# Mixing and dispatch in turns with the scan, transposed Y, two-id rows and paired tokens in a two-layer language model kernel

## The chip, the cores and the metric

The kernel runs on one core of a Trainium2 chip. Its engines are TensorE (PE, with its weight loads as PEld), VectorE (DVE), ScalarE (ACT) and GpSimd (POOL); SyncE (SP) issues transfers. Each engine runs its own list of instructions in order and waits for others by semaphores. The time is that of one launch in microseconds on the device, as the median of several runs.

## What is computed

4096 tokens (16 sequences of 256), 128 features. The reference, cut:

```python
h = _L0_tok_ref(x, conv_w)                  # sum of 3 gathered rows: previous, own and next token
h = h + _L0_attn_ref(_layernorm(h), ...)    # complex linear recurrence over time
h = h + _L0_ffn_ref(_layernorm(h), ...)     # 8 experts, best 2 of each token, 512 wide
h = h + _L1_attn_ref(_layernorm(h), ...)    # softmax attention, 8 heads
h = h + _L1_ffn_ref(_layernorm(h), ...)     # 8 experts, best 2, 256 wide

# _L0_attn_ref:
W = V_scaled * (1 - alpha) + dft * alpha    # 128 x 128 complex; V from a linear solve
h = einsum(x, W); x_in = cat(h.real, h.imag) @ mix_w.T + mix_b
s_t = decay * s_(t-1) + x_in_t              # associative_scan over time
source = cat(s.real, s.imag) @ proj_w.T + proj_b
x_out = ((h * t_decay + source * forcing) @ inv(W)).real
```

## The kernel before

The tokens are 32 tiles of 128 (NT), worked in 8 chunks of 4 tiles (NC, CH; CW = 512 columns). A tile holds 128 consecutive tokens, one to a partition; a sequence is two tiles.

**Embedding and matrices.** POOL gathers each tile's three table rows into `G` (32 indirect DMAs). For a chunk PE forms the shifted sum in bank 6 with twelve float32 matmuls (shift down, shift up, and one element across tiles), DVE adds the middle row to give `h`, norms it, and PE and ACT transpose it into `xT`. Two inverses are found by Newton steps: S (for the solve, 13 steps) and B (for inv(W), 21 steps). The first 5 (ALONE) are done for both together; S's other 8 go into the embedding loop, one to a chunk; B's other 16 stand two to a chunk in the scan's loop. A step is T = A X, R = 2 I - T, X' = X R and Y' = R Y, where Y is the transpose of X and is computed by matmuls of its own (`newton_xy`, `newton_y`). Its real and imaginary parts make each product four or two matmuls of 256 columns.

**Scan.** For each chunk PE multiplies `xT` by `MT` (`mix`), DVE turns it by a table (4 operations from PSUM), adds, scans (L1123), turns it back in two products and adds (L1125 to L1129) into `state`. All eight chunks are scanned one after another. The steps of B end with `Wi`, `GH` and `cst`, which the mixing needs.

**Mixing, routing and dispatch.** Then a loop goes over the chunks: PE's product with `GH` (`mixed`) into bank 3, ACT adds `cst` and writes `OT` (L795), PE transposes (`mixed_turned`), DVE adds to `h` (L1291) and takes statistics, ACT takes the root, DVE scales (`xn`, L1060), PE transposes, ACT copies (`xnT`, and `xrow` with the bfloat16 high part), PE multiplies by the router, DVE picks the two best experts (`route_dve`, `choices`), PE counts the tokens ahead (`count_pe`), and DVE works out each token's place (`places`, `pos`). POOL scatters each tile's rows to `xbuf` in DRAM, once to each choice: `dispatch`, 8 indirect DMAs a chunk, 64 a layer. The row is 258 elements of bfloat16: high part, low part and the place in `ybuf` for the result. As that number differs by choice, POOL copies it into the row first (L596), and before the second choice waits until the first one's transfers have read the row.

**Transfers on SP.** After the gathers SP writes 16.5 MB of blank rows to each of the two layers' `xbuf` (`clear`, L349), and behind them loads the 2 MB of down weights into `stages[2]` (L424). ACT copies these to bfloat16 (`W0[2]`, L784) and DVE takes the remainder (L1133); the stages of the other two weights are loaded and split later (L820, L1318).

**FFN.** 40 slots of 256 rows: SP loads rows by a table of blocks that DVE works out once all places are known (`tables`), PE transposes and multiplies, ACT and DVE apply the gate, POOL scatters results to `ybuf` (L639). All of `xbuf` must be written first. The attention works on chunks in a loop, with the routing of layer 1 two chunks behind, and its dispatch uses the same `dispatch`. The last stage adds the results, and SP stores a chunk of `h` in rows of 512 bytes.

## Time and profile before

| | us |
|---|---|
| median of 3 runs | 982.76 (980.32 to 983.27) |
| the profiled execution | 987.43, its span 985.6 |
| mean granted clock of PE | 0.838 of full |
| PE, DVE, POOL, ACT busy | 691.9, 604.9, 497.1, 397.0 |
| embedding, with Newton steps | 46 to 107 |
| scan, with Newton steps of B | 115 to 200 |
| mixing, routing and dispatch | 208 to 330 |
| FFN 0 | 338 to 522 |
| attention, with routing 1 | 531 to 829 |
| FFN 1, last stage | 833 to 985.6 |

The shares of busy time are means over stages that are bound by different engines. The rows further down have their times in microseconds from the start of the span; those of a timeline give start, duration, engine, line, operation, what is written and read, the count, and in brackets the idle time of the engine before it and what ended it.

### The profile page before, as it was taken

The numbers are of one execution on the slowest core, as the hardware profiler recorded it, in microseconds if no ns is written. First come the engines' busy times: TensorE is split into PE (matmuls) and PEld (weight loads), VectorE is DVE, ScalarE is ACT, GpSimd is POOL, SyncE is SP. The second block draws the span as 40 slices with busy tenths as digits, with TensorE's granted clock in tenths as the row PEclk, the third lists the DMA queues.
The fourth block names the chain that finished last, engine by engine and source line by source line (L and its number), as shares of the span: only waits on it lengthen the run. The fifth ranks groups of instructions, "written<-read, shape, count | busy, mean of one in ns | idle before, by whom it ended". The sixth has DMA issues, their size and how long they took to land.

```text
span 985.6 us, 20800 instructions
## 1 busy us (share of the span) xinstructions
PE 691.9 (70%) x6032; PEld 521.1 (53%) x6033; DVE 604.9 (61%) x1615; ACT 397.0 (40%) x761; POOL 497.1 (50%) x758
## 2 busy tenths in 40 slices
PE   3999778768830299999991577878888851999810
PEld 2888555435420188888891244555454431888600
DVE  3466599837774177787674465667755523777616
ACT  1234333432231055555551255554564520555500
POOL 6784290004778357776454022264643453577750
PEclk9999899977855599999996677887787855999955
DMA  6599997040111413121113311212211001333225
GB/s 211 157 263 297 300 299 270 2 170 25 46 53 34 139 49 99 55 57 54 54 30 128 124 62 41 65 55 66 65 53 49 21 29 50 85 93 102 69 86 184
DMA packets 65335, 100.84 MB, mean 102 GB/s; under 512 B 10330, under 2 KB 45918, under 8 KB 64512
## 3 DMA queue, kind: packets, MB, share of 16 engines
q1 hardware_dynamic: 53584, 73.84, 24.6%
q0 software_dynamic: 11696, 26.32, 8.4%
q8 instruction: 28, 0.46, 0.2%
q14 instruction: 27, 0.22, 0.1%
HBM read 76.97 MB, written 59.05 MB: 138 GB/s over the span
## 4 chain that ended last, share of the span: by engine, by line
PE 55%; issue 12%; DVE 11%; POOL 10%; ACT 6%; DMA 4%; SPq 2%; DVEq 1%; POOLq 0%; ACTq 0%
PE PS L1422 44%; PE PS L1647 7%; POOL xbuf L598 5%; DVE early L1336 3%; POOL ybuf L639 2%; PE PS L1616 2%; DVE h L1275 2%; ACT xn L907 2%; DMA ybuf<-work 1%; ACT work L880 1%; PE PS L1455 1%; DVE st L1045 1%; POOL xrow L596 1%; DMA early<-xbuf 1%; ACT early L775 1%
## 5 line engine op out<-in xcount | busy, mean ns | idle before, releaser
L639 POOL DMA_INDIRECT ybuf<-work x160 | 172.0, 1075 | 113.6 <-ACT work L847 69.0
L1422 PE MATMUL PS<-work,region 128*128 128x256 bf16 (+1 forms) x1472 | 163.5, 343 | 0.0
L598 POOL DMA_INDIRECT xbuf<-xrow,pos x128 | 132.4, 1034 | 41.9 <-POOL xrow L596 21.4
L834 ACT ACTIVATE work<-PS 128x512 f32<-128x512 f32 x120 | 71.6, 597 | 167.5 <-PE PS L1422 167.5
L1422 PEld LDWEIGHTS PS<-work,region 128*128 (+1 forms) x1472 | 108.0, 109 | 30.3 <-issue 12.1
L1336 DVE TENSOR_REDUCE early<-PS 128x4 f32<-128x1024 f32 x64 | 78.2, 1222 | 72.7 <-PE PS L1422 66.4
L1250 DVE TENSOR_TENSOR work<-work,PS 128x512 f32<-128x512 f32 x120 | 82.5, 687 | 64.5 <-PE PS L1422 55.1
L1422 PE MATMUL PS<-early 128*128 128x256 f32 x416 | 105.0, 396 | 11.1 <-ACT early L768 5.8
L1647 PE MATMUL PS<-region,work 128*128 x1440 | 101.2, 220 | 5.2 <-ACT work L847 4.4
L1422 PEld LDWEIGHTS PS<-early 128*128 128x128 f32 x416 | 79.2, 197 | 32.7 <-ACT early L768 10.1
L1647 PEld LDWEIGHTS PS<-region,work 128*128 128x128 bf16 x1440 | 88.8, 98 | 12.4 <-issue 8.5
L1616 PE MATMUL PS<-idb,early 128*128 128x128 bf16 x320 | 32.1, 225 | 84.2 <-DMA early<-xbuf 49.7
L1255 DVE TENSOR_TENSOR work<-work 128x512 bf16<-128x512 f32 x120 | 87.6, 730 | 1.3 <-ACT work L838 1.2
L596 POOL COPY xrow<-cn 128x2 int32<-128x2 int32 x64 | 16.5, 258 | 134.4 <-DVE pos L1187 134.2
L1422 PE MATMUL PS<-region 48*128 48x256 f16 x512 | 67.1, 317 | 15.7 <-DVE early L1336 6.3
L880 ACT ACTIVATE work<-PS 128x1024 f32<-128x1024 f32 x64 | 65.2, 1019 | 25.6 <-PE PS L1422 25.5
L838 ACT ACTIVATE work<-work 128x512 bf16<-128x512 f32 x120 | 74.7, 623 | 0.3 <-DVE work L1250 0.3
L1236 DVE COPY work<-PS 128x512 bf16<-128x512 bf16 x80 | 33.6, 420 | 58.3 <-PE PS L1616 58.3
L1455 PE MATMUL PS<-sh_sb,xn 128*128 128x128 f32 x128 | 24.6, 325 | 62.2 <-ACT xn L907 27.9
L1616 PEld LDWEIGHTS PS<-idb,early 128*128 128x128 bf16 x320 | 21.2, 100 | 87.9 <-issue 86.2
L1422 PE MATMUL PS<-work,xT 128*128 128x256 bf16 x480 | 60.3, 277 | 0.0
L1275 DVE SCALAR_TENSOR_TENSOR h<-region,wts,h 128x128 f32<-128x128 f32 (+1 forms) x128 | 37.3, 353 | 36.3 <-SPq L411 33.1
(313 smaller groups left out, 1222.3 us busy)
## 6 DMA issues: line engine op xcount, KB each, us to landing
xbuf<-blank SPq DMA_DIRECT2D x2, 16512.0 KB, 96.4
early<-xbuf SPq DMA_DIRECT2D x80, 129.0 KB
region<-ybuf SPq DMA_DIRECT2D x32, 256.0 KB, 4.8
region<-stack_dram SPq DMA_DIRECT2D x96, 64.0 KB, 2.3
region<-w SPq DMA_DIRECT2D x2, 2048.0 KB, 45.7
stack_dram<-HL SPq DMA_DIRECT2D x16, 256.0 KB, 2.1
region<-w POOLq DMA_DIRECT2D x3, 1024.0 KB, 5.6
ybuf<-work POOLq DMA_INDIRECT x160
```

What stands on the lines that cost most here:

```text
L598: pool.indirect_dma_start(xbufs[layer], bass.IndirectOffsetOnAxis(ap=pos[:, t, k:k + 1], axis=0), xrb[:, t, :], None).then_inc(s_scat[2 if ...
L639: pool.indirect_dma_start(ybuf, bass.IndirectOffsetOnAxis(ap=dest[:, n, a:a + 1], axis=0), ysb[:, n % 4, a, :], None, bounds_check=2 * CAP ...
L834: act.activation(sg[:, j % 2, :], bank[2 * (j % 2)], ACT.Silu).then_inc(f_sg, 1)
L838: act.activation(hh[:, (j - 1) % 4, :, :].rearrange("p c n -> p (c n)"), h32[:, (j - 1) % 2, :], ACT.Copy).then_inc(f_hh, 1)
L880: act.activation(PT[:, p % 2, 4 * (p // 2):4 * (p // 2) + 4, :].rearrange("p s n -> p (s n)"), PS[:, 0:2, :].rearrange("p a n -> p (a n)") ...
L1250: dve.tensor_tensor(h32[:, j % 2, :], sg[:, j % 2, :], bank[2 * (j % 2) + 1], ALU.mult).then_inc(f_hm, 1)
L1255: dve.tensor_tensor(hl[:, (j - 1) % 4, :, :].rearrange("p c n -> p (c n)"), h32[:, (j - 1) % 2, :], hh[:, (j - 1) % 4, :, :].rearrange("p ...
L1275: last = dve.scalar_tensor_tensor(row, Y[:, k, ds(i * CH + j, 1), :].rearrange("p a f -> p (a f)"), wts[:, k, ds(i * CH + j, 1)], row, ALU ...
L1336: dve.tensor_reduce(rows_, PS[:, 2:4, :].rearrange("p a (c n) -> p a c n", c=2), AX, ALU.max, negate=True).then_inc(a_mx, 1)
L1422: return pe.matmul(o, lhsT, rhs, start=first, stop=last)
L1616: last = pe.transpose(o[:, at:at + P], xs[:, j // per, t, a * P:(a + 1) * P], idb[:, :])
L1647: last = pe.matmul(bank[6 + m][:, tw], x[:, j % 4, c, tw], w, start=(q == c == t == 0 and w is w_hi and x is hh), stop=(q == per - 1 and c ...
```

## The change

- **Turns.** AHEAD = 4 chunks are scanned first, and the first half of the fifth. Then the lists of PE, ACT and DVE are written out turn by turn, m = 0 to 8: mixing and norm of chunk m, routing and places of chunk m - 1, and between them the remaining scans, in halves (`scan_in`, `scan_out`). The scaling of the norm goes from DVE to ACT (`scaled`), with bias and scale from `scales`. The two halves of a weight split stand in turns 6 and 7.
- **Newton.** Y is no product any more: PE transposes the new X (`newton_turn`) and ACT or DVE copies it. Eight steps of B now stand in the embedding loop, and eight are left for the scans of the first four chunks.
- **Rows with two ids.** A row has 260 elements, with the first choice's id ahead and the second's behind. The first choice's scatter writes elements 0 to 257, the second's 2 to 259, each into its place; the reader takes the smaller id. The copies and the wait are gone from `dispatch`. Places are counted in words of two elements.
- **Neighbouring tokens.** A partition holds two consecutive tokens of a sequence, in two tiles. Half of the neighbour sums stay within a partition and are made by POOL (16 additions), PE's twelve shift matmuls become two of 256 columns, and `xT` is written in order of time. Rows of the output are 1024 bytes.

```diff
-ROW = 2 * P + 2
+ROW = 2 * P + 4
+SENT = 2 * P + 2
+        AHEAD = NC // 2
...
+            for c in range(NC):
+                pool.wait_ge(s_gath[c], 16 * CH)
+                g = G[:, c * CH:(c + 1) * CH, :, :].rearrange("p (b j) k f -> p j b k f", j=2)
+                pool.tensor_tensor(g[:, 1, :, 1, :], g[:, 1, :, 1, :], g[:, 0, :, 0, :], ALU.add)
+                pool.tensor_tensor(g[:, 0, :, 1, :], g[:, 0, :, 1, :], g[:, 1, :, 2, :], ALU.add).then_inc(s_in, 1)
...
-                def rows(k, first):
-                    link(pool.tensor_copy(xid[:, first:first + 2, 0], ids[:, k, first:first + 2]))
-                    for t in range(first, first + 2):
-                        pool.indirect_dma_start(xbufs[layer], bass.IndirectOffsetOnAxis(ap=pos[:, t, k:k + 1], axis=0),
-                                                xrb[:, t, :], None).then_inc(s_scat[2 if k else (t - t0) // 2], 16)
+                flat = xbufs[layer].rearrange("r (w e) -> (r w) e", e=2)
                 for k in choices:
-                    for half in range(2):
-                        if k:
-                            pool.wait_ge(s_scat[half], 16 * 2 * (r + 1))
-                        rows(k, t0 + 2 * half)
+                    for t in range(t0, t0 + CH):
+                        pool.indirect_dma_start(flat,
+                                                bass.IndirectOffsetOnAxis(ap=pos[:, t, k:k + 1], axis=0),
+                                                xra[:, t, 2 * k:2 * k + SENT], None
+                                                ).then_inc(s_scat[2 if k else (t - t0) // 2], 16)
...
+            def newton_turn(n, k):
+                m, s = mats[n], NS[n]
+                y = bank[m["banks"][2]]
+                pe.wait_ge(s["u"], k + 1)
+                pe.transpose(y[:, 0:P], re(m["X"]), IDN)
+                pe.transpose(y[:, P:256], im(m["X"]), IDN).then_inc(s["y"], 1)
...
+            act.wait_ge(s_stg[0], 16)
+            act.activation(W0[2][:, 0, :], stages[2], ACT.Copy).then_inc(s_w2, 1)
             mixed(0)
+            for m in range(NC):
+                norm_root(NC + m)
+                if m + 1 < NC:
+                    mixed(m + 1)
+                scaled(m)
+                norm_evac(NC + m, xnT[:, :], bank[4])
+                route_act(NC + m, m)
+                if m == AHEAD + 1:
+                    split_act(0)
+            split_act(1)
...
+            for i in range(AHEAD):
+                scan_in(i)
+                scan_out(i)
+            scan_in(AHEAD)
+            dve.wait_ge(s_w2, 1)
+            dve.tensor_tensor(W0[2][:, 1, :], stages[2], W0[2][:, 0, :], ALU.subtract).then_inc(s_w2, 1)
+            for m in range(NC + 1):
+                if m < NC:
+                    mixed(m)
+                if m:
+                    low_parts(m - 1, m - 1)
+                if m in (1, 3):
+                    scan_in(AHEAD + (m + 1) // 2)
+                if m == 4:
+                    scan_out(AHEAD + 2)
+                if m < NC:
+                    scales(m)
+                if m:
+                    route_dve(m - 1, m - 1)
+                    choices(m - 1)
+                if m in (0, 2):
+                    scan_out(AHEAD + m // 2)
+                if m == 4:
+                    scan_in(AHEAD + 3)
+                if m == 5:
+                    scan_out(AHEAD + 3)
+                if m == NC - 2:
+                    split_dve(0, 0, E * F0 // 2)
+                if m == NC - 1:
+                    split_dve(0, E * F0 // 2, E * F0 // 2).then_inc(s_wlo, 1)
+                if m:
+                    places(m - 1, m - 1)
...
+            for m in range(NC + 1):
+                if m in (0, 2, 3):
+                    mix(AHEAD + 1 + (m + 1) // 2)
+                if m + 1 < NC:
+                    mixed(m + 1)
+                    mixed_turned(m + 1)
+                if m < NC:
+                    norm_pe(NC + m, bank[4])
+                    route_pe(NC + m, m, 0)
+                if m:
+                    count_pe(m - 1)
```

ACT, from the last Newton step of B to the first norm (`early` holds the matrices, L784 and L836 are the copy of `stages[2]`, L795 and L823 write `OT`), before:

```order
L775 ACTIVATE early<-PS,sc_sb 128x256 [waits x_B]
L776 ACTIVATE early<-PS,sc_sb 128x128
L784 ACTIVATE region<-region 128x4096 [waits s_stg0]
L786 ACTIVATE Wi<-PS 128x256 [waits s_wi]
L788 ACTIVATE GH<-PS 128x256 [waits s_gh]
L789 ACTIVATE GH<-PS 128x128
L790 ACTIVATE cst<-PS 128x1
L795 ACTIVATE OT<-PS,cst 128x512 [waits s_ot,s_ghs]
```

and now:

```order
L765 ACTIVATE early<-PS 128x256 [waits y_B]
L808 ACTIVATE Wi<-PS 128x256 [waits s_small]
L810 ACTIVATE GH<-PS 128x256 [waits s_small]
L811 ACTIVATE GH<-PS 128x128
L812 ACTIVATE cst<-PS 128x1
L836 ACTIVATE region<-region 128x4096 [waits s_stg0,s_small_sb]
L823 ACTIVATE OT<-PS,cst 128x512 [waits s_ot]
L744 ACT_TABLE_LOAD
L744 ACTIVATE sd<-mv,epst 128x4 [waits s_mv]
```

The copy of the stage has moved from ahead of `Wi` to between `cst` and the first `OT`; both lists wait there for the same transfer.

DVE, turn m = 4 (`work` holds the scan's arrays, L1308 adds to `h`, L1154 to L1158 end chunk 6's scan, L1315 and L1317 are the scales), now:

```order
L1308 TENSOR_TENSOR h<-h,PS 128x512
L1072 BN_STATS st<-h 128x6 x4
L1077 BN_AGGR mv<-st 128x2 x4
L1184 TENSOR_TENSOR xrow<-xn,xrow 128x4x128
L1154 TENSOR_TENSOR work<-work,tabP 128x1024
L1155 TENSOR_TENSOR work<-work,tabP 128x1024
L1158 TENSOR_TENSOR region<-work 128x1024
L1315 RECIPROCAL rs<-sd 128x4
L1317 SCALAR_TENSOR_TENSOR nb<-mv,rs 128x4
L1164 COPY lg<-PS 128x32
L1168 MAX mx<-lg 128x8 x4
```

Between the low parts and the scales now stand operations that before were all done ahead of the first addition to `h`.

POOL, the first chunk's dispatch, before:

```order
L596 COPY xrow<-cn 128x2 [waits pool_chain,s_lo,s_pos,s_c2,s_zero0]
L598 DMA xbuf<-xrow,pos 32768x258 [waits pool_chain]
L598 DMA xbuf<-xrow,pos 32768x258
L596 COPY xrow<-cn 128x2
L598 DMA xbuf<-xrow,pos 32768x258 [waits pool_chain]
L598 DMA xbuf<-xrow,pos 32768x258
L596 COPY xrow<-cn 128x2 [waits s_scat0]
```

and now:

```order
L659 COPY xrow<-cn 128x32 [waits pool_chain,s_c2]
L660 COPY xrow<-cn 128x32
L615 DMA xbuf<-xrow,pos 4259840x2 [waits s_lo,s_pos,s_zero0,pool_chain]
L615 DMA xbuf<-xrow,pos 4259840x2 x7
L615 DMA xbuf<-xrow,pos 4259840x2 [waits s_pos,s_lo]
```

The copies are made once for all tiles, and a chunk's eight DMAs stand in a row.

## Rows read from the trace of the kernel before

**Rows 1.** The page, chain that ended last, shares of the span by line.

```profile
PE PS L1422 44%; PE PS L1647 7%; POOL xbuf L598 5%; DVE early L1336 3%; POOL ybuf L639 2%; PE PS L1616 2%; DVE h L1275 2%; ACT xn L907 2%; DMA ybuf<-work 1%; ACT work L880 1%; PE PS L1455 1%; DVE st L1045 1%; POOL xrow L596 1%; DMA early<-xbuf 1%; ACT early L775 1%
```

**Rows 2.** Windows: us, busy PE, PEld, DVE, ACT, POOL, clock, DMA share, GB/s.

```profile
232.00:330.00 98.00, 38.98 (x229) 24.78 (x228) 58.33 (x270) 22.26 (x30) 78.73 (x97) 0.65 0.14 44
```

**Rows 3.** Timeline, POOL's dispatch in layer 0 and PE's first transposes of FFN 0.

```profile
232.18 0.19 POOL L596 COPY xrow<-cn 128x2 int32<-128x2 int32 x1 [84.90 <-DVE pos L1187]
...
313.92 0.97 POOL L598 DMA_INDIRECT xbuf<-xrow,pos  x1 [0.28 <-POOL xrow L596]
...
328.73 0.96 POOL L598 DMA_INDIRECT xbuf<-xrow,pos  x1 [0.30 <-issue]
...
338.40 0.59 PE L1616 MATMUL PS<-idb,early 128*128 128x128 bf16 x4 [49.14 <-DMA early<-xbuf]
```

**Rows 4.** Sources L349 (clears) and L424 (`stages[2]`): issue, and time to landing.

```profile
L349 SPq DMA_DIRECT2D xbuf<-blank x2: 713/22836/44959, 45.1 to 45.8; - x2
...
DMA to landing us min/median/max: 68.2/96.4/124.5
...
L424 SPq DMA_DIRECT2D region<-w x1: 51650/51650/51650, 90.8 to 90.8; - x1
...
DMA to landing us min/median/max: 84.3/84.3/84.3
```

**Rows 5.** Source L775: ns min/median/max, first and last start in us.

```profile
L775 ACT ACTIVATE early<-PS,sc_sb x16: 474/474/475, 118.8 to 199.0; 128x256 f32<-128x256 f32 x16
```

**Rows 6.** Timeline, DVE, the scan of the first chunk and the second's start.

```profile
115.30 1.41 DVE L1113 SCALAR_TENSOR_TENSOR work<-PS,vec,tabQ 128x512 f32<-128x512 f32 x2 [9.32 <-PE PS L1422]
...
119.32 2.29 DVE L1123 TENSOR_TENSOR_SCAN work<-ttmp,work 128x1024 f32<-128x1024 f32 x1
121.65 1.22 DVE L1125 TENSOR_TENSOR work<-work,tabP 128x1024 f32<-128x1024 f32 x1
...
125.19 1.40 DVE L1113 SCALAR_TENSOR_TENSOR work<-PS,vec,tabQ 128x512 f32<-128x512 f32 x2
```

**Rows 7.** Timeline, POOL behind its tables, and an addition of 256 columns.

```profile
116.36 0.19 POOL L533 TENSOR_TENSOR s_<-s_ 128x1 f32<-128x1 f32 x1 [31.68 <-ACT s_ L760]
...
136.93 0.73 POOL L573 TENSOR_TENSOR PF<-PF,sq 128x256 f32<-128x256 f32 x1
```

**Rows 8.** Timeline, the stage's copy and split, and statistics; source L1291, the additions to `h`.

```profile
199.57 3.61 ACT L784 ACTIVATE region<-region 128x4096 bf16<-128x4096 f32 x1
...
203.22 4.43 DVE L1133 TENSOR_TENSOR region<-region 128x4096 bf16<-128x4096 f32 x1 [8.41 <-ACT region L784]
...
216.97 0.38 DVE L1050 BATCH_NORM_AGGREGATE mv<-st 128x2 f32<-128x6 f32 x4 [0.15 <-DVE st L1045]
...
L1291 DVE TENSOR_TENSOR h<-h,PS x8: 686/687/689, 215.1 to 275.4; 128x512 f32 x7, 128x512 f32<-128x512 f32 x1
```

**Rows 9.** Timeline, ACT and PE, norm and router of the attention's last chunk.

```profile
807.50 1.65 ACT L907 ACTIVATE xn<-h,nb,rs 128x128 f32<-128x128 f32 x4 [8.10 <-POOL nb L668]
...
811.08 1.88 PE L1422 MATMUL PS<-Wr,xnT 128*128 128x8 f32 x8 [0.77 <-ACT xnT L734]
...
815.43 0.54 PE L1422 MATMUL PS<-mk,trb 128*128 128x8 bf16 x14 [2.47 <-DVE mk L1170]
```

**Rows 10.** Timeline, PE, four later records of the mixing product, in two turns.

```profile
244.42 3.28 PE L1422 MATMUL PS<-region,GH 128*128 x4
...
251.15 1.88 PE L1422 MATMUL PS<-region,GH 128*128 x4
```

**Rows 11.** Timeline, POOL beside operations of DVE.

```profile
301.51 4.41 DVE L1318 TENSOR_TENSOR region<-work,region 128x4096 bf16<-128x4096 f32 x1
...
301.91 4.86 POOL L598 DMA_INDIRECT xbuf<-xrow,pos  x1 [0.28 <-POOL xrow L596]
...
119.42 2.19 POOL L543 TENSOR_TENSOR s_<-s_ 128x1 f32<-128x1 f32 x1
```

**Rows 12.** Timeline, POOL, the last scatter of layer 1.

```profile
827.71 0.96 POOL L598 DMA_INDIRECT xbuf<-xrow,pos  x1 [0.30 <-issue]
```

More of the change, by code:

```diff
@@ L813, in weights_act @@
                 act.activation(wts[:, 1, :], wts[:, 0, :], ACT.Exp).then_inc(s_e21, 1)
-            def split_act():
-                after(act, s_ot, NC)
-                for m in range(2):
-                    act.wait_ge(s_stg[m], 32 - 16 * m)
-                    act.activation(W0[m][:, 0, :], stages[m], ACT.Copy).then_inc(s_whi, 1)
             def ffn_act(layer):
@@ L1279, in combine, with mixed, scales, split_dve @@
                     after(dve, s_comb, 2 * c + k + 1)
+            def mixed(i):
+                after(dve, s_otT, i + 1)
+                dve.tensor_tensor(h[:, ds(i * CH, CH), :], h[:, ds(i * CH, CH), :],
+                                  bank[6][:, :].rearrange("p (t f) -> p t f", f=P), ALU.add).then_inc(s_h1, 1)
+                after(dve, s_h1, i + 1)
+                norm_stats(i + NC, rows(i))
+            def scales(m):
+                after(dve, s_sd, NC + m + 1)
+                dve.reciprocal(rs[:, 0, :], sd[:, 0, :]).then_inc(s_rs, 1)
+                after(dve, s_rs, NC + m + 1)
+                dve.scalar_tensor_tensor(nb[:, 0, :], mv[:, 0, :, 0], -1.0, rs[:, 0, :], ALU.mult, ALU.mult
+                                         ).then_inc(s_nb, 1)
+            def split_dve(m, at, n):
+                dve.wait_ge(s_whi, m + 1)
+                return dve.tensor_tensor(W0[m][:, 1, at:at + n], stages[m][:, at:at + n], W0[m][:, 0, at:at + n],
+                                         ALU.subtract)
+            dve.wait_ge(s_c2, 32)
             dve.memset(one[:, :], 1.0)
+            dve.memset(word[:, :, 0:1], 0.0)
+            dve.memset(word[:, :, 1:2], 1.0)
             dve.memset(etab[:, 0:2], 0)
@@ L1314, in _ @@
             dve.memset(nm[:, :, :], 0.0)
             tables(0)
-            for m in range(2):
-                dve.wait_ge(s_whi, m + 1)
-                dve.tensor_tensor(W0[m][:, 1, :], stages[m], W0[m][:, 0, :], ALU.subtract).then_inc(s_wlo, 1)
+            split_dve(1, 0, E * F0).then_inc(s_wlo, 1)
             ffn_dve(0)
@@ L1514, in _ @@
             embed(NC - 1)
+            newton_turn("S", STEPS_S)
             norm_pe(NC - 1)
```

324 lines of the change are left out of this document (146 added, 178 removed).

## The prediction

> **What bounds the kernel now.** I read the chain that ended last by line first: 44% of the span is one helper's matmuls, and the scatters to `xbuf` (POOL, L598) hold 5% [rows 1], so the chain changes its engine on the way and has to be read by stretches. The windows show where: between 232 and 330 us PE is busy 39 of 98 us and POOL 79 [rows 2]. POOL's rows say why. It copies its first row numbers at 232.18, and its last scatter begins at 328.73 and ends at 329.69; FFN 0's first transposes start at 338.40, 8.7 us later [rows 3]. A scatter takes 0.96 us and 0.30 of issue. Each pair has a copy of 0.20 and 0.28 us of its wait ahead [rows 3], so a chunk of eight costs 4 x (0.97 + 0.30 + 0.96 + 0.28 + 0.20), 10.85 us.
>
> A second fact is in the rows of the large transfers. The two clears of `xbuf` are issued at 45 us and land after 68.2 and 124.5 us; the load of `stages[2]`, issued at 90.83 behind them on the same queue, lands after 84.3 us, at 175.1 [rows 4]. Before, nobody noticed: ACT copies that stage at 199.57, once B's Newton steps are done.
>
> **The stretch up to the first mixed chunk.** The change takes half of the scans out from ahead of the mixing, and eight of B's sixteen late Newton steps move into the embedding loop. A Y product of two 256-column matmuls becomes two transposes, and the embedding needs two matmuls of 256 columns instead of twelve of 128. All of this would save time where PE is the bound, and I cost it at nothing, because another wait covers it. Bounds: a late step of B takes 5.35 us with its share of the `mix` matmuls (15 steps from 118.8 to 199.0 [rows 5]), so eight take 42.8. Counted from 115.3, with no help from the shorter embedding loop, they end at 158, and with some 8 us for the products to `GH`, an estimate from ACT's end of the Newton steps at 199.5 and the first `h` add at 215, half of which is mixing, at 166. DVE needs four scans at 9.9 and one half, 6.3 (all but three operations of 1.22) [rows 6]: 115.3 + 39.6 + 6.3 = 161. POOL's 16 new additions (0.73 us each by one of that size, 12 us) delay its tables, after which it stood idle for 31.7 us [rows 7]. But ACT's order has the copy of `stages[2]` ahead of the first `OT`, and this wait ends at 175.1. The blank rows grow from 258 to 260 elements, 0.8% of the clears' 124.5: 176.1. So ACT copies until 179.7 (3.61), DVE subtracts until 184.2 (4.43), then adds to `h`; before it did so at 215.1 [rows 8]. **The mixing starts 31 us earlier**, and if the cover were gone (a stage landing before 152) it would be some 20 more.
>
> **A turn of mixing and routing.** DVE's turn m: add, statistics (from 215.1 to 217.35, 2.24 us to `mv` [rows 8]), low parts 0.7, scales 0.5: 3.5 us to `nb`. Then a chain runs through ACT, PE, ACT, PE that I take from the attention's last chunk, where it stands bare: ACT's four scalings start at 807.50, the router's matmuls end at 812.96, the count takes 0.54 [rows 9]: 6.05 us with gaps. DVE does route and choices meanwhile (3.0), then places, 1.2. So a turn without scan takes 3.5 + 6.05 + 1.2 + 0.1, **10.85 us**, where the old loop had 8.6 (seven turns from 215.1 to 275.4 [rows 8]): the old one ran the norm a chunk ahead, the new one has count(m-1) on PE queued behind norm and router of m. PE's own list in a turn is the mixing product, 4.9 us at half clock and 2.8 at full (1.5 times the 3.28 and 1.88 of its four later records [rows 10]), `OT` 0.7, and the chain: 12 us at half clock, since ACT's scalings are queued behind `OT`(m+1). The granted clock was 0.65 in this stretch [rows 2], so PE changed between its levels of 1.2 and 2.4 GHz, and I take 11.4. Scan halves: one before the scales costs all its time (6.3 or 3.7), one behind the choices only what passes 3.05 us (0.6, or 6.3).
>
> First places: 184.2 + m = 0 (2.4 + 0.9 + 3.7, or PE's `mix`, product and transposes; 7) + m = 1 (2.4 + 1 + 0.7 + 6.3 + 0.5 + 6.05 + 1.2 = 18.2) is 209.6. Turns 2 to 7: 13.4 (PE has a `mix` in it too), 17.2, 17.8, 12, 11.4, 11.4. Places end at 209.6, 223, 240.2, 258, 270, 281.4, 292.8; the last, without a mixing ahead, at 298.
>
> **POOL.** No copy, no wait for the first choice: 8 x (0.96 + 0.30), 10.1 us a chunk, 0.7 less. Up to chunk 4 it waits for places. Chunk 4 at 270, and from there POOL is the later: half a weight split (2.2 us) falls in each of chunks 4 and 5, then 294.6, 304.7, 314.8, and DVE's whole split of the other stage stops it for 4. That is because a scatter that began 0.4 us into such an operation took 4.86 us, to 0.85 behind its end [rows 11]. **End 318.8 instead of 329.7: 10.9 us.**
>
> Here the trace and a page part. The Trainium skill ("SBUF — State Buffer", Who interferes with whom) says that a `tensor_tensor` with two SBUF inputs contends with GpSimd's reads alone, and infers that descriptor generation, which needs the write interface, is not held up; by that the splits would cost POOL nothing. The row is of such an operation and shows the stop, so the sum goes by the row.
>
> Beside the scans, bounds again: nothing, or all of the 7.2 us of two-input operations in a chunk. Small POOL operations got in at the boundaries there (one took 2.19 beside a scan of 2.29 [rows 6, 11]); a scatter's 0.85 us after it got in fits under a neighbour of 1.22. I take nothing, as those turns are longer than POOL's 10.1; in full it would be 6 us more. So the end lies between 315.6 (full clock) and 326 (half clock, all locks).
>
> **After it.** FFN 0, the attention and FFN 1 keep their instructions; the row grows by four bytes, an id is a minimum of two, the token order changes nothing that is summed over. In the attention POOL is not late, except at its end: four scatters stand ahead of the last norm (1.2 us less, with an idle issue of 0.7 that was there) and eight of the last chunk, of which the last began at 827.71 [rows 12], end 1.0 us sooner: 2.2. Output rows of 1024 bytes instead of 512: a few tenths of 2.3 us, not counted.
>
> Sum: 10.9 + 2.2 = 13.1 us. The profiled execution took 987.43 us (span 985.6, 1.8 around it), 4.7 above the median of the three runs; the difference I apply to the median: 982.8 - 13.1 = 969.7, said as **969.5**.
>
> **Rivals.**
> *More than the sum (0.22).* PE runs at its higher level in the turns (315.6, 3 us), and in the attention the copies' 0.95 us a chunk come off each norm that ACT waits for, 7 us: 959.5. For it: the norm of a chunk is queued on POOL behind four scatters; against: the chain has 5% of the span, 49 us, on the scatters [rows 1], which the dispatch from 275 to 330 and the last chunk's fill by themselves.
> *Locks do not reach the issues (0.04).* If POOL's descriptor work is not stopped by two-input operations, 8.4 us come off the end: 961. The second of [rows 11] speaks against it. This is the result that the Trainium skill's rule above, in "SBUF — State Buffer", would give.
> *Turns in series: nothing gained (0.08).* If a turn is PE's list at half clock plus DVE's 2.7 us up to `mv`, because `OT` and scalings never overlap the norm, it is 14.7 us: places end at 307, POOL at 331, the time is about 982.
> *Slower (0.10).* The scatter's target is now addressed in words of two elements, 130 to a row. If an issue costs more for that, every one on POOL's path pays: the last 32 of layer 0 and 12 at the end. From 0.3 us an issue on, 44 x 0.3 = 13 us, the gain is gone; at 0.5 us the time is 992, as the earlier chunks then fall behind too. No row shows such an address; the elements moved are the same 258, which speaks against it.
> My forecast has 0.56.
>
> **How the numbers follow.** About 0.3% (3 us) is what a measurement of this kernel can tell from no change. Faster: 0.56 + 0.22 + 0.04 = 0.82; same 0.08; slower 0.10. The forecast's own range is 966 to 977; with the cases of more gain, and 0.18 left out above, 955 to 980.
>
> **What would show it.** Right: ACT idle for 15 to 25 us before its copy at about 176; DVE's first add to `h` near 184; POOL's first scatter near 210, its last ending at 314 to 326; turns of 11 to 12 us. Wrong: a first add before 170 (the stage is no gate), scatters of over 1.1 us without a DVE operation beside them, turns under 9 or over 14, or a change of over 3 us in a FFN or in the attention.

## The result and the profile after

The changed kernel takes 955.83 us (median of 4 runs, 950.28 to 958.49), the kernel before 981.54 beside it; the ratio is 0.9732, interval 0.9683 to 0.9781. I had forecast 969.5: the sign was right, the gain is twice what I said (26 us for 13).

The stretch of [rows 2] now reads as follows (windows: us, busy PE, PEld, DVE, ACT, POOL, clock, DMA share, GB/s):

```profile
177.00:201.00 24.00, 16.84 (x63) 9.37 (x62) 18.62 (x57) 7.38 (x16) 0.05 (x1) 0.78 0.23 89
...
201.00:302.00 101.00, 48.74 (x226) 28.58 (x224) 72.65 (x272) 31.25 (x52) 72.30 (x65) 0.62 0.19 64
```

The chain that ended last, in order of time (start, us, what), from the end of the Newton steps to FFN 0:

```profile
142.41 26.97 another core or an unknown queue
169.47 3.62 ACT region L836
173.12 4.43 DVE region L1342
...
300.55 2.29 DMA xbuf<-xrow,pos
304.00 6.06 DMA early<-xbuf
```

The first piece is the wait for the load of `stages[2]`. Its queue is named in the rows of the two lines on SP (clears, then the load), which answer to [rows 4]:

```profile
L361 SPq DMA_DIRECT2D xbuf<-blank x2: 713/20942/41172, 45.1 to 45.9; - x2
...
DMA to landing us min/median/max: 63.4/91.1/118.7
...
L436 SPq DMA_DIRECT2D region<-w x1: 53032/53032/53032, 87.1 to 87.1; - x1
...
DMA to landing us min/median/max: 82.3/82.3/82.3
```

The timeline has the gate, POOL's first scatter of chunks 0 to 4, the scatter beside DVE's last split, the last one, and FFN 0's first transposes, as [rows 3] and [rows 8] had them:

```profile
169.47 3.62 ACT L836 ACTIVATE region<-region 128x4096 bf16<-128x4096 f32 x1 [27.05 <-DMA region<-w]
...
173.12 4.43 DVE L1342 TENSOR_TENSOR region<-region 128x4096 bf16<-128x4096 f32 x1 [25.21 <-ACT region L836]
177.46 0.68 DVE L1308 TENSOR_TENSOR h<-h,PS 128x512 f32<-128x512 f32 x1
...
200.95 1.15 POOL L615 DMA_INDIRECT xbuf<-xrow,pos  x1 [66.70 <-DVE pos L1211]
...
212.70 0.97 POOL L615 DMA_INDIRECT xbuf<-xrow,pos  x1 [1.43 <-DVE pos L1211]
...
228.44 0.97 POOL L615 DMA_INDIRECT xbuf<-xrow,pos  x1 [4.27 <-DVE pos L1211]
...
244.55 0.96 POOL L615 DMA_INDIRECT xbuf<-xrow,pos  x1 [4.71 <-DVE pos L1211]
...
253.98 0.96 POOL L615 DMA_INDIRECT xbuf<-xrow,pos  x1 [0.30 <-DVE pos L1211]
255.25 0.96 POOL L615 DMA_INDIRECT xbuf<-xrow,pos  x1 [0.30 <-issue]
...
287.04 4.32 POOL L615 DMA_INDIRECT xbuf<-xrow,pos  x1 [0.30 <-issue]
...
300.55 0.97 POOL L615 DMA_INDIRECT xbuf<-xrow,pos  x1 [0.30 <-issue]
...
310.19 0.58 PE L1673 MATMUL PS<-idb,early 128*128 128x128 bf16 x4 [31.70 <-DMA early<-xbuf]
```

The scatter at 253.98 is the eighth of chunk 3: the places of chunk 4 came while it was next in line, and POOL reached chunk 4 at 255.25, without a wait for them.

ACT stood idle for 27 us and DVE for 25 ahead of the first addition to `h`, which came at 177.5 (before: 215.1). POOL's last scatter ends at 301.52 (329.69), FFN 0 starts at 310.19 (338.40): 28.2 us sooner. FFN 0 takes 192.9 us (192.8). From the first weighted sum of its results to the start of the last scatter of layer 1 the attention takes 293.3 (296.5). Together 31.1 us between the two profiled executions; the medians are 25.7 apart, as the profiled execution of before was 5.9 above its median and that of the changed kernel 0.5.

### The profile page after: what moved, and what is told of

Same layout as the page of the kernel before. It is cut to its first block, busy times and chain, and to the rows that moved or that the text cites. A ratio compares the mean times of both kernels' runs of the same rounds, so it can differ in the third digit from the quotient of the medians.

```text
span 954.5 us, 19920 instructions
## 1 busy us (share of the span) xinstructions
PE 656.4 (69%) x5788; PEld 485.9 (51%) x5789; DVE 590.5 (62%) x1584; ACT 393.0 (41%) x764; POOL 495.9 (52%) x712
## 4 chain that ended last, share of the span: by engine, by line
PE 47%; DVE 12%; issue 12%; POOL 12%; ACT 7%; DMA 4%; another core or an unknown queue 3%; SPq 1%; DVEq 1%; POOLq 0%; ACTq 0%
PE PS L1475 35%; PE PS L1704 7%; POOL region L464 3%; POOL xbuf L615 3%; DVE early L1389 3%; POOL ybuf L652 3%; PE PS L1673 2%; ACT xn L937 2%; DVE h L1300 2%; PE PS L1515 2%; DMA ybuf<-work 1%; ACT work L910 1%; DVE st L1072 1%; ACT xn L831 1%
## 5 line engine op out<-in xcount | busy, mean ns | idle before, releaser
L615 POOL DMA_INDIRECT xbuf<-xrow,pos x128 | 135.7, 1060 | 171.5 <-DVE pos L1211 120.1
L1475 PE MATMUL PS<-work,region 128*128 128x256 bf16 (+1 forms) x1472 | 165.5, 349 | 0.0
L1475 PE MATMUL PS<-early 128*128 128x256 f32 x280 | 75.0, 401 | 8.7 <-DVE early L1061 5.4
L1515 PE MATMUL PS<-sh_sb,xn 128*128 128x128 f32 x128 | 25.2, 330 | 70.6 <-ACT xn L937 27.3
L1475 PEld LDWEIGHTS PS<-early 128*128 128x128 f32 x280 | 51.2, 198 | 22.9 <-DVE early L1061 6.7
L1515 PEld LDWEIGHTS PS<-sh_sb,xn 128*128 128x128 f32 x128 | 17.4, 167 | 76.7 <-ACT xn L937 27.6
```

What stands on the lines that cost most here:

```text
L615: pool.indirect_dma_start(flat, bass.IndirectOffsetOnAxis(ap=pos[:, t, k:k + 1], axis=0), xra[:, t, 2 * k:2 * k + SENT], None).then_inc(s_ ...
L1475: return pe.matmul(o, lhsT, rhs, start=first, stop=last)
L1515: last = pe.transpose(dest[:, j * P:(j + 1) * P], xn[:, j, :], IDN)
```

## The experiments

Twelve kernels were run. "First add" is the first addition to `h` in the mixing, "POOL ends" the end of the last scatter of layer 0, "attention" the length named above, all in us of the profiled execution.

| | stage's copy | first add | POOL ends | FFN 0 starts | attention | median us | ratio to before |
|---|---|---|---|---|---|---|---|
| before | 199.6 | 215.1 | 329.7 | 338.4 | 296.5 | 981.54 | |
| changed | 169.5 | 177.5 | 301.5 | 310.2 | 293.3 | 955.83 | 0.9732 (0.9683 to 0.9781) |
| e1, load first | 138.6 | 149.8 | 274.3 | 283.0 | 293.3 | 935.03 | 0.9523 (0.9493 to 0.9553) |
| e2, before, load first | 199.6 | 215.1 | 327.0 | 335.9 | 295.9 | 983.26 | 1.0006 (0.9980 to 1.0032) |
| e3, scans first | 166.3 | 186.0 | 296.8 | 305.5 | 297.6 | 955.60 | 0.9727 (0.9695 to 0.9759) |
| e4, both | 144.0 | 187.2 | 298.1 | 307.1 | 297.5 | 955.13 | 0.9690 (0.9637 to 0.9743) |
| e5, late split | 165.2 | 173.2 | 294.3 | 300.4 | 291.6 | 948.57 | 0.9697 (0.9649 to 0.9746) |
| e6, copies back | 164.1 | 172.0 | 303.6 | 312.3 | 295.6 | 960.59 | 0.9813 (0.9774 to 0.9853) |
| e7, before, rows of 260 | 199.9 | 214.5 | 327.7 | 336.6 | 297.5 | 987.79 (one) | |
| e9, load first, halves moved | 143.0 | 154.2 | 272.2 | 281.0 | 292.6 | 928.62 | 0.9479 (0.9444 to 0.9515) |
| e10, scans first, Newton late | 169.4 | 179.7 | 288.7 | 297.6 | 294.3 | 944.55 | 0.9632 (0.9607 to 0.9658) |
| e12, POOL's loads behind | 167.5 | 175.5 | 300.7 | 305.4 | 296.8 | 956.14 | 0.9734 (0.9692 to 0.9775) |
| e14, price of the product | 168.3 | 176.3 | 301.7 | 310.7 | 292.8 | 957.24 | 0.9757 (0.9702 to 0.9812) |
| e11, four edits | 142.9 | 152.7 | 266.4 | 272.5 | 296.7 | 921.27 | 0.9382 (0.9350 to 0.9414) |

**The gate.** e1 moves one transfer, and so does e2 in the kernel before:

```diff
+            sp.dma_start(stages[2], w0[:, 2, :]).then_inc(s_stg[0], 16)
             clear(0)
             clear(1)
...
-            sp.dma_start(stages[2], w0[:, 2, :]).then_inc(s_stg[0], 16)
```

> The changed kernel with one transfer moved: SP issues the load of stages[2] ahead of the two clears instead of behind them. In the trace of the changed kernel ACT waits 27.1 us for that load before its copy (169.5) and DVE 25.2 us for the copy; DVE's last scan half ended at 147.9, ACT's cst at 142.4. Theory (the landing of stages[2] is the gate of the first mixed chunk): the load lands near 55, ACT copies behind cst, DVE's first addition to h stands at 147.9 + 4.4 = 152 to 154 instead of 177.5, the turns follow unchanged, POOL's last scatter ends at 276 to 280 instead of 301.5, and the time falls by 22 to 26 us to about 931. Rival (the copy is only where the waiting shows, and PE's Newton steps or the products for GH are as late): the first addition moves by less than 8 us and so does the time. Second rival (the scatters now run beside the second clear and get slower): first addition as in the theory, but scatters well over 0.97 us or landings over 4 us, and a gain of 10 to 18 us.

> The same move of the load in the kernel before. Theory: nothing, within 2 us of it, as its copy of stages[2] started at 199.6 behind B's Newton steps, 24 us after the landing; first addition to h at 215. Rival (the order of the transfers is worth something by itself, by freeing SP's queue or the DMA engines): 5 us or more faster.

The load then lands 7.5 us after its issue instead of 82.3, and the additions to `h` in e1 are these (ns, first and last start):

```profile
L1308 DVE TENSOR_TENSOR h<-h,PS x8: 679/680/682, 149.8 to 237.6; 128x512 f32<-128x512 f32 x8
```

27.7 us sooner than in the changed kernel, POOL's end 27.2 sooner, and the median 20.8 less, a little under the 22 I had as the least (its profiled execution, the fastest of its four, is 26.3 under that of the changed kernel). In the kernel before, the same edit gives nothing. The stage is the gate of the changed kernel and of that kernel alone.

**What the gate covers.** e3 takes the interleaving out (all scans, then `mix` 5 to 7, then turns without scans); e4 adds e1's edit.

```diff
-            for i in range(AHEAD):
+            for i in range(NC):
                 scan_in(i)
                 scan_out(i)
-            scan_in(AHEAD)
```

> The changed kernel without the interleaving: all eight chunks are scanned before the first turn, as in the kernel before, and the turns hold mixing, norm, routing and places alone. DVE's three and a half remaining scans (33.4 us) then lie mostly in the 25 us for which it waited for stages[2]: last scan at 181, split to 186, first addition to h near 186 instead of 177.5. Theory (the interleaving gives nothing while the stage is the gate, as each scan half lengthens a turn that the wait had made room for): places of chunk 0 near 200 as before, the others every 10 to 11 us, POOL without the 4 to 5 us waits for chunks 2 and 3, last scatter ends at 288 to 293 instead of 301.5: 8 to 13 us FASTER than the changed kernel. Rival (interleaving is where the gain came from): 8 us or more slower than the changed kernel.

> Both: all scans ahead of the turns, and stages[2] loaded ahead of the clears. Theory: the copy is then hidden behind the scans, which end at 181, so the load's place is worth at most 1 to 2 us here: the same as with the scans first alone, and 10 to 15 us slower than the changed kernel with only the load moved. So the load's place and the interleaving are worth something only together. Rival (the load's place acts by itself): 20 us or more faster than with the scans first alone.

e3 is as fast as the changed kernel (955.60) where I had expected 8 to 13 us less, e4 is as fast as e3 (955.13), as expected, and e1 is 20 us faster than e4. So the load's place and the interleaving pay only together; the turns by themselves brought nothing that these runs can tell, and in the profiles POOL even ends 4.7 us sooner without them. e3's first addition stood at 186.0 as expected, but its first scatter at 207.4 and not 200. PE and DVE in e3's turn 1 show why (first two rows PE, then DVE):

```profile
194.37 2.05 PE L1464 MATMUL PS<-xT,GH 128*128 128x512 f32 x2
196.21 3.21 PE L1464 MATMUL PS<-region,GH 128*128 128x512 f32 x4
...
205.45 0.19 DVE L1200 TENSOR_TENSOR early<-PS,cnt 128x32 f32<-128x32 f32 x1 [8.51 <-PE PS L1464]
```

The product of chunk 2 takes from 194.37 to 199.42, 5.1 us, at a granted clock of 0.58 in that stretch, ACT's scalings are queued behind its `OT`, and DVE waits 8.5 us for the count. This is the PE-bound turn of my prediction. It exists, but where DVE has a scan half to do before the scales, as in turns 1, 3 and 4 of the changed kernel, the product lies beside the scan.

e14 puts the price of the product for Y back on PE: two products of 256 columns ahead of each pair of transposes.

```diff
+                for part_ in (re, im):
+                    mm(y[:, 0:256], part_(m["X"]), cat(m["X"]), True, True)
                 pe.transpose(y[:, 0:P], re(m["X"]), IDN)
```

> The changed kernel with the price of the product for Y put back on PE: ahead of the two transposes of each of the 34 steps stand two products of 256 columns into the same bank, which the transposes then overwrite (results unchanged). A pass over X and Y took PE 1.99 us before, one over X now 1.03, the two transposes 0.44, the added pair about 0.5. Theory (my prediction's: the load of stages[2] covers what PE saves): MT comes at about 107 instead of 99, GH at 152 to 156 instead of 142, DVE's scans up to the gate end near 156 instead of 148, all ahead of the load's landing at 164 to 170, so the first addition to h stays at 172 to 178 and the time within 3 us of the changed kernel. Rival (what PE saves is on the path): 7 us or more slower, first addition behind 182.

DVE's wait for the copy falls from 25.2 to 11.5 us, and the first addition stays within 1.2 us of where it was:

```profile
171.93 4.43 DVE L1342 TENSOR_TENSOR region<-region 128x4096 bf16<-128x4096 f32 x1 [11.53 <-ACT region L836]
176.27 0.68 DVE L1308 TENSOR_TENSOR h<-h,PS 128x512 f32<-128x512 f32 x1
```

`GH` came at 160.3 instead of 142.1, 18 us later, more than I had expected, and still ahead of the stage. MT came at 111.7 instead of 99.2. For the product, the prediction's "cost it at nothing, because another wait covers it" is shown. For the shorter shift matmuls and the moved steps no such run was made; that they are covered too follows from the 25 us for which DVE waited.

e10 is e3 with all sixteen later steps of B behind the embedding, two to a chunk (PE's part of the edit; the lists of ACT and DVE follow it):

```diff
-            for i in range(AHEAD):
-                mix(i + 1)
-                for k in range(ALONE + NC + 2 * i, ALONE + NC + 2 * i + 2):
+            for i in range(NC):
+                if i + 1 < NC:
+                    mix(i + 1)
+                for k in range(ALONE + 2 * i, ALONE + 2 * i + 2):
```

> The kernel with all scans ahead of the turns, and all sixteen later Newton steps of B behind the embedding, two to a chunk, as in the kernel before (with the transposed Y). In the trace with the scans first, DVE's scans set the first addition to h (scans from 102 to 181, addition at 186), and ACT had GH at about 142. A late step takes 4.4 us there with its share of mix, against 5.35 before. Theory (what ends the stretch is DVE's scans; the place of B's steps counts only if they pass them): 16 steps from about 100 end at 170, GH at 178 to 182, first addition at 186 to 190, the time within 4 us of the kernel with the scans first (955.6). Rival (moving the steps into the embedding is what brought the 29 us at the first addition): first addition at 205 or later and 975 us or more.

Neither theory had it: e10 is 11 us *faster* than e3. The embedding loop is shorter without B's steps (MT at 91.0 instead of 99.7), DVE's scans start at 95.98 instead of 102.30, 6.3 us sooner, and they alone set the first addition:

```profile
175.38 4.42 DVE L1338 TENSOR_TENSOR region<-region 128x4096 bf16<-128x4096 f32 x1
179.72 0.68 DVE L1305 TENSOR_TENSOR h<-h,PS 128x512 f32<-128x512 f32 x1
```

PE's steps ended at about the same time (`GH` at 169.0). So with all scans ahead, moving Newton steps into the embedding costs time: 6.3 us at the first addition and 7.9 at FFN 0's start. The other 3.3 of the 11 us lie in the attention, whose code is the same. e10 is also 11 us faster than the changed kernel itself, which has the interleaving and the moved steps and e10 has neither: as built, behind the late load, these two parts of the change gained nothing together. What brought e10's first addition from 215.1 to 179.7 is then the cheaper PE work of the embedding and of Y, which lets the scans start sooner and PE's steps end ahead of them, so that nothing but the split follows. How the 35 us divide was not tried apart. An estimate for MT, which came at 112.8 before and at 91.0 in e10: e14's products made it 12.5 us later with 26 steps ahead of it, so the transposes are worth 8.7 us for e10's 18 steps, and the paired tokens the other 13.

**Why the stage landed sooner.** e7 is the kernel before with `ROW = 2 * P + 4`, the last two elements unused (POOL zeroes them once).

> The kernel before with rows of 260 elements (520 bytes) instead of 258 (516), the last two unused; a scatter then writes 260 elements. The clears' blank tile, which is repeated over the whole buffer, grows from 4128 to 4160 bytes. Seen so far: the second clear lands 124.5 and 125.5 us after its issue with 516 bytes, and 113.7 to 122.7 (median 118) with 520 in seven kernels, against the 125.5 that my prediction took. Theory (the size of the row itself makes the writes faster): the second clear lands after 113 to 119 us, although all else is the kernel before; the time stays within 3 us of it. Rival (something else in the changed embedding loop makes room for the clears): 123 to 126 us.

The clears of e7, from issue to landing; [rows 4] had 124.5 for the second:

```profile
DMA to landing us min/median/max: 61.2/89.7/118.3
```

The window 45 to 90 us of e7 (the same columns as above):

```profile
45.00:90.00 45.00, 41.40 (x265) 36.72 (x264) 27.57 (x105) 17.33 (x34) 34.46 (x130) 1.00 0.97 296
```

and in the kernel before:

```profile
45.00:90.00 45.00, 41.40 (x265) 36.72 (x263) 28.16 (x106) 17.34 (x33) 34.60 (x130) 1.00 0.97 265
```

The engines' rows are nearly the same; the traffic rose from 265 to 296 GB/s. With more bytes in a row the clears were 6 us shorter. e7 is one profile, but the kernels that differ only in what else they do agree with it: with the load behind the clears the second one lands after 124.5 us with 516 bytes and after 113.7 to 118.7 in eight kernels with 520; with the load ahead of them it is 125.5 with 516 (e2) and 118.3 to 122.7 in four with 520. The direction is shown, the size only within these ranges, and why the longer row is faster was not tried. Of the time e7 says nothing: its one run of 987.79 us is 6 above the median of before and next to the profiled execution of before, 987.43.

**The turns.** In e9 (on top of e1) no scan half stands ahead of the scales, and PE's `mix` moves with them:

```diff
-                if m in (1, 3):
-                    scan_in(AHEAD + (m + 1) // 2)
-                if m == 4:
-                    scan_out(AHEAD + 2)
...
-                if m in (0, 2):
+                if m in (0, 2, 4):
                     scan_out(AHEAD + m // 2)
-                if m == 4:
-                    scan_in(AHEAD + 3)
+                if m in (1, 3, 5):
+                    scan_in(AHEAD + (m + 1) // 2)
```

> The kernel with the load ahead of the clears, and the scan halves of the turns moved: none stands ahead of the scales any more, all stand behind the choices, where DVE is idle for 3.1 us of each turn while ACT and PE work for the count (turns 0 to 5 hold out 4, in 5, out 5, in 6, out 6, in 7 with out 7). Theory (DVE's list plus a fixed chain of 5.4 us from the scales to the count sets a turn): turns 1 and 3 are 3.1 us shorter, turn 4 is 6.3 shorter, turn 5 is 6.3 longer; places of chunk 3 at 205 instead of 217 and those of chunk 4 at 220 instead of 226; POOL's last scatter ends 4 to 6 us sooner than with the load moved alone (268.5 to 270.5 instead of 274.3), as POOL is then the bound for the first four chunks; 4 to 6 us faster than that kernel. Rival (PE's list of product, transposes, norm and router sets a turn, as my prediction had it for the turns without a scan): no turn gets under 11 us and the end moves by less than 2 us.

POOL's first scatters of chunks 0, 2, 3 and 4 in e9, and DVE's places of chunks 2 and 3:

```profile
174.54 1.15 POOL L615 DMA_INDIRECT xbuf<-xrow,pos  x1 [38.22 <-DVE pos L1211]
...
197.28 0.17 DVE L1211 SCALAR_TENSOR_TENSOR pos<-early,word 128x8 int32<-128x8 f32 x1 [0.15 <-DVE early L1208]
...
198.22 0.97 POOL L615 DMA_INDIRECT xbuf<-xrow,pos  x1 [0.99 <-DVE pos L1211]
...
207.22 0.17 DVE L1211 SCALAR_TENSOR_TENSOR pos<-early,word 128x8 int32<-128x8 f32 x1
...
208.95 0.97 POOL L615 DMA_INDIRECT xbuf<-xrow,pos  x1 [0.30 <-issue]
...
224.67 0.96 POOL L615 DMA_INDIRECT xbuf<-xrow,pos  x1 [4.66 <-DVE pos L1211]
```

From the first addition POOL ends after 118.0 us; in e1 it was 124.5 (149.8 to 274.3). The 6.5 us are the theory's 4 to 6 and a little more. Turns 1 and 3 are 3.6 and 3.2 us shorter than in e1, turn 4 is 6.2 shorter and turn 5 is 6.5 longer, as expected. The places of chunk 3 followed those of chunk 2 by 9.9 us, so PE's list does not hold every turn at 11 and over. POOL waited for chunk 4 again (4.66 us), behind the long turn 5. The first addition came 4.4 us later than in e1, though nothing ahead of it was touched, so in the profiles POOL ends only 2.1 us sooner; the median fell by 6.4.

**POOL's own list.** e6 puts the copies' cost back into `dispatch`, e5 puts DVE's last split behind the scatters, e12 holds POOL's two loads for FFN 1 until the first rows of FFN 0 are there:

```diff
+                        if t % 2 == 0:
+                            link(pool.tensor_copy(spare[:, :], ids[:, k, t:t + 2]))
```

```diff
+            for k in range(3):
+                dve.wait_ge(s_scat[k], 8 * NT * (1 + k // 2))
             split_dve(1, 0, E * F0).then_inc(s_wlo, 1)
```

```diff
                     pool.wait_ge(s_wlo, 2)
+                    pool.wait_ge(f_x[3], 16)
                     stage(0)
```

> The changed kernel with the cost of the old row numbers put back: ahead of each pair of scatters POOL copies two numbers into a spare tile and waits for that copy (the computed rows stay as they are). Expected from the prediction's own step: a pair costs 2.71 instead of 2.54 us, 0.7 us a chunk, on POOL's path from chunk 3 on (5 chunks, 3.4 us) and at the end of the attention (6 pairs, 1.0 us): 4 to 5 us slower, last scatter of layer 0 at 305. Rival (in the attention the norm on POOL waits behind the scatters, and every chunk pays): the attention, from the first weighted sum at 503.1 to the last scatter's end at 797.4, gets more than 4 us longer. Rival (the copies were hidden): within 1 us.

e6 is 4.8 us slower, inside the expected 4 to 5, but by luck: its stage was copied 5.4 us sooner, and from the first addition its POOL took 131.5 us where the changed kernel took 124.1, 7.5 for the 3.4 expected. 1.4 of it lies ahead of chunk 3, where e12 and e14, without copies, are 1.0 and 1.2 longer too. From chunk 3's first scatter on it is 6.1: the copies' 3.4, and 2.7 because scatters began sooner after the start of DVE's operations and were stopped longer (2.72 and 2.62 us beside the half splits for 1.99 each, 4.89 beside the whole one for 4.32). So the removed copies are worth more in layer 0 than I said; in the attention the 2.3 us more lie within the scatter shown below.

> The changed kernel, with DVE's last weight split (4.42 us at 286.1) put behind a wait for all scatters of layer 0. In the trace of the changed kernel the scatter that began 0.9 us into it took 4.32 us instead of 0.97. Theory (the issue of a scatter stands still while DVE runs a two-input operation from SBUF): no scatter over 2.1 us is left at the end, the last one ends at about 298.2 instead of 301.5; the split then runs from about 300.5 to 305, ahead of FFN 0's first matmuls, which move from 311.7 to 308.3; 3 us faster. Rival (the stop costs nothing at the end, because the queue of transfers catches up, or DVE's split is now what FFN 0 waits for): POOL ends 3.3 us sooner or not, and FFN 0's start stays within 1 us of 310.

> The changed kernel, with POOL's two loads of FFN 1's weights (1 MB each, issued at 301.52, right behind its last scatter) held until the first four loads of rows of FFN 0 have landed; SP issues those from 304.00. With the last split late, FFN 0's first transposes stood 6.1 us behind the last scatter's end instead of 8.7, and I ask whether that is the split or POOL's loads, which were then also issued later than the rows'. Theory (the 2 MB lie ahead of the first rows in the DMA engines): the first transposes come 6.0 to 6.7 us behind the last scatter's end, 2 to 2.5 us sooner, the time falls by that. Rival (the rows' own chain of four issues and their landing takes the 8.7 us, and the earlier start came from the split's place): 8.5 to 8.8.

The end of e5, where the last scatter no longer stands beside the split:

```profile
293.37 0.97 POOL L615 DMA_INDIRECT xbuf<-xrow,pos  x1 [0.30 <-issue]
...
295.91 4.43 DVE L1322 TENSOR_TENSOR region<-work,region 128x4096 bf16<-128x4096 f32 x1 [14.95 <-DMA xbuf<-xrow,pos]
...
300.44 0.58 PE L1675 MATMUL PS<-idb,early 128*128 128x128 bf16 x4 [27.06 <-DVE region L1322]
```

and of e12:

```profile
303.17 19.83 SPq L378 DMA_DIRECT2D early<-xbuf  x9
...
305.41 0.58 PE L1674 MATMUL PS<-idb,early 128*128 128x128 bf16 x4 [27.79 <-DMA early<-xbuf]
...
309.46 1.16 POOL L622 DMA_DIRECT2D region<-w  x2 [8.75 <-DMA early<-xbuf]
```

In e5 POOL ends 121.1 us after the first addition instead of 124.1: the stopped issue cost 3 us, as expected, and no scatter of the last two chunks is over 1.1. The median is 7.3 us lower, not 3, in part because this kernel's stage was copied 4.2 us sooner; its four runs lie between 944 and 956. By the inference of the Trainium skill that my prediction weighed ("SBUF — State Buffer", Who interferes with whom) this split could not have stopped it; the row of 4.32 and its absence in e5 show that a scatter is stopped. The scatter also reads its targets, `pos`, from SBUF, and reads are what that section of the Trainium skill does let contend; the runs do not tell whether that read or the making of the descriptors stopped. FFN 0 also starts 6.1 us behind POOL's end, not 8.7, and e12 says why: with POOL's 2 MB held back the distance is 4.7, less than the 6.0 to 6.7 expected. The rows' loads, issued at 304.00 in the changed kernel, had landed 6.2 us later behind those 2 MB; in e12 they land 2.2 after their issue, and in e5 it is the split that FFN 0 waits for.

In e12's profile FFN 0 starts 4.8 us sooner (2.0 of it is the first addition), and the median is the same (956.14). The attention, whose code nobody touched, took 296.8 us for 293.3. All the kernels with the changed attention have it between 291.6 and 297.6. Over the whole of it the granted clock was 0.73 to 0.74 in the four at 296.7 and more, and 0.74 to 0.77 in the seven below. In e3, whose attention is 4.3 us longer than in the changed kernel, it was 0.78 for 0.86 in the same 72 us, 189 us behind the first weighted sum (changed kernel, then e3):

```profile
692.00:764.00 72.00, 58.92 (x590) 36.53 (x593) 41.73 (x125) 41.33 (x66) 32.36 (x49) 0.86 0.13 42
```

```profile
688.00:760.00 72.00, 61.16 (x558) 36.72 (x556) 39.25 (x108) 40.33 (x65) 31.68 (x49) 0.78 0.13 40
```

So e12's and e3's gains ahead of FFN 0 may have gone there, or the medians of four runs are too coarse for them. Whether the clock sets the length of the attention was not shown, and this stays open.

**All together.** e11 has e1, e9, e5 and e12 in one:

> All that helped together: stages[2] loaded ahead of the clears, the scan halves behind the choices, the last split behind the last scatter, POOL's loads behind the first rows. Theory (the three edits act on different places: the start, the turns, the end of POOL's list): with the halves moved the median was 928.6; 3 us less for the scatter that no longer stops, 2.5 for the start of FFN 0, though the late split itself then ends 6.0 us behind the last scatter and so allows no more: 922 to 925, first transposes 6.1 us behind the last scatter's end. Rival (the end is held by the split, or by POOL's later loads, whose pieces the FFN's weights wait for): 927 or more, with FFN 0 or the attention longer by 2 us.

921.27 us, a ratio of 0.9382, 7.4 us less than e9 and just under the range expected. FFN 0 starts 6.1 us behind POOL's last scatter. It beats both kernels by far: 34.6 us less than the changed one, 60 less than before.

## Why the prediction was half right

**Right: the gate, the covered savings, POOL as the second bound.** ACT idles for 27 us (I had said 15 to 25) and copies at 169.5; e1, e2 and e14 show the gate and its cover. With the cover gone the first addition came 27.7 us sooner, where I had said some 20. The rival of a slower issue is out: the scatters with the target in words of two elements have a median of 967 ns, before 966. From chunk 4 on POOL no longer waited for places, as forecast. The stop beside the splits is real (e5), against the rival that left it out. Turns in series (14.7 us) did not happen.

**Wrong: POOL's end, 301.5 for 318.8.** The 17.3 us are in three steps:

| step | forecast | measured | off by |
|---|---|---|---|
| first add | 184.2 | 177.5 | 6.7 |
| from there to the places of chunk 4 | 85.8 | 76.3 | 9.5 |
| from there to POOL's end | 48.8 | 47.8 | 1.0 |

*The landing.* "The blank rows grow from 258 to 260 elements, 0.8% of the clears' 124.5: 176.1." I scaled a time by its bytes, and it went down by 5.8. The rate did not stay the same with the new row size; e7, where the stage lands at 168.9, shows that the row size alone does it. No row of before could tell me, but the bound was one-sided where it should have had both sides.

*The turns.* From one addition to `h` to the next (forecast, then measured): m = 0, 7 and 6.4; m = 1, 18.2 and 16.1; m = 2, 13.4 and 11.9; m = 3, 17.2 and 15.7; m = 4, 17.8 and 16.1; m = 5, 12 and 10.0; m = 6, 11.4 and 11.2; m = 7, 11.4 and 10.1. The turn m = 5, with no half ahead of the scales, shows the terms (DVE's additions and places, ACT's `OT` and scalings, PE's router and products; the first row is from the turn ahead of it, the last two from the one behind it):

```profile
241.75 2.95 PE L1475 MATMUL PS<-region,GH 128*128 128x512 f32 x4
...
243.68 0.68 DVE L1308 TENSOR_TENSOR h<-h,PS 128x512 f32<-128x512 f32 x1
...
246.15 0.67 ACT L823 ACTIVATE OT<-PS,cst 128x512 f32<-128x512 f32 x1
...
246.80 1.65 ACT L831 ACTIVATE xn<-h,nb,rs 128x128 f32<-128x128 f32 x4
...
250.39 1.87 PE L1475 MATMUL PS<-Wr,xnT 128*128 128x8 f32 x8 [0.77 <-ACT xnT L749]
252.11 0.52 PE L1475 MATMUL PS<-mk,trb 128*128 128x8 bf16 x14
252.49 2.06 PE L1475 MATMUL PS<-xT,GH 128*128 128x512 f32 x2
...
252.67 0.19 DVE L1200 TENSOR_TENSOR early<-PS,cnt 128x32 f32<-128x32 f32 x1
...
253.59 0.17 DVE L1211 SCALAR_TENSOR_TENSOR pos<-early,word 128x8 int32<-128x8 f32 x1
253.68 0.68 DVE L1308 TENSOR_TENSOR h<-h,PS 128x512 f32<-128x512 f32 x1
...
254.33 3.48 PE L1475 MATMUL PS<-region,GH 128*128 128x512 f32 x4
...
257.85 0.69 ACT L823 ACTIVATE OT<-PS,cst 128x512 f32<-128x512 f32 x1 [1.62 <-PE PS L1475]
```

10.0 us: 3.1 up to the scalings (I had 3.5), 5.9 from there to the count (6.05), 1.0 for the places (1.2). So the chain is the prediction's, but its bare turn of 10.85 was 0.9 too long, and turns 1, 3, 4 and 5 carry that; the halves in turns 3 and 4 added 5.8 and 6.1 us where I had 6.3 and 6.95. The step that failed in its mechanism is the one above them: "12 us at half clock, since ACT's scalings are queued behind `OT`(m+1) ... I take 11.4". In turn 5 the product had been done beside the scan half of turn 4 (its last matmuls end at 244.7), and `OT` did not wait. In turn 6 the rule held: the product ran from 252.49 to 257.81, ACT's `OT` waited 1.62 us for it, and the turn took 11.2. But by then POOL was the later, and it cost nothing. I had seen PE's sum of work and not its place in the turn.

*POOL's own list.* Its last 32 scatters took 46.3 us (255.25 to 301.52) for my 48.8: a half split stopped a scatter for 1.0 us where I had 2.2, the whole one for 3.4 where I had 4. What a split costs POOL depends on where in it the scatter begins: 1.1 us behind the start of a half it lost 1.0, 0.3 behind it, in e3, 1.8. It began them 1.5 us behind the places, as it was still at chunk 3.

*The end and the attention.* 2.2 us were forecast and 3.2 seen in one pair of profiles; with lengths of 291.6 to 297.6 for the changed code and 295.9 to 297.5 for the old one this term is neither confirmed nor refuted.

The rival "more than the sum" came nearest in its time (959.5), but not in its reasons: PE's clock in the turns was 0.61 to 0.78, not at the higher level throughout, and the attention was 3.2 us shorter, not 7. Its nearness is luck.

## What to carry to other kernels

When a change takes work off the engine that was late, first look for what was issued early, lands late and was never waited for: here a 2 MB load behind 33 MB of clears took 20 of the 47 us that were to be had, and one moved line gave them back (e1). Move work between engines' lists and measure the gate in the same study, as an interleaving whose room a wait takes away is worth nothing until the wait is gone. In a loop of turns, write down when each engine's piece can start, not only how long its list is: here PE's product of 5 us cost nothing where the turn before held a scan half, and 1.2 us in turn 6, where it had to start behind the count.

## What the runs showed of the hardware

- Clears from a tile of 4160 bytes (rows of 520) ran at 294 to 306 GB/s between 45 and 90 us, from one of 4128 (rows of 516) at 265 (kernels with the load behind the clears); in e7 and the kernel before the work of the engines beside them was the same.
- A transfer on SP's queue did not pass the ones ahead of it: 2 MB took 7.5 us ahead of the two clears and 82.3 behind them, and the three landed in order (108.5, 164.6, 169.4 us). The Trainium skill ("DMA: Bandwidth & Descriptors", Queues, rings and completion order) says that a ring's descriptors are consumed in order on each DMA engine; the trace agrees.
- POOL's 2 MB, issued 2.5 us ahead of SP's rows, delayed their landing from 2.2 to 6.2 us though the queues are different ones.
- A `tensor_tensor` of DVE with both inputs in SBUF held a scatter that began during it until 0.8 to 0.9 us behind its own end: the scatter took 4.32 us for 0.97 beside one of 4.4 us, 1.99 beside one of 2.3, 1.96 beside those of 1.2 in a scan half, 1.5 beside the low part's 0.66.
- The same attention code took 291.6 to 297.6 us, with a mean granted clock of 0.73 to 0.77.
